# Softmax sums inverted in PSUM and spread by selection matmuls, with eight expert steps at another place

**Profiler page.** How to read it: one execution, slowest core, us unless ns; L and a number is a source line. 1 busy time by engine, 2 the same in 40 slices (tenths; PEclk the granted TensorE clock), 3 DMA queues, 4 the chain that set the end, 5 groups by cost and what they waited for, 6 DMA issues and landing times.

```text
span 3171.0 us, 47901 instructions
## 1 busy us (share of the span) xinstructions
PE 2887.6 (91%) x16000; PEld 1603.7 (51%) x16000; DVE 2643.7 (83%) x7469; ACT 608.5 (19%) x969; POOL 1160.1 (37%) x1061
## 2 busy tenths in 40 slices
PE   7999989999899998899988999989989899899970
PEld 3664446644466444664456544564446644466430
DVE  5259888898878988799887989879897898878998
ACT  0331023210231113210132101321013210232000
POOL 1005623155322544126440273404633056231565
PEclk9999999999999999999999999999999999999995
DMA  4115844267433674237742475525844168442664
GB/s 153 41 54 191 265 140 128 80 205 246 139 119 113 202 243 126 91 126 230 238 136 69 144 257 187 151 62 175 273 160 140 60 204 277 139 134 86 203 179 123
DMA packets 214517, 498.56 MB, mean 157 GB/s; under 512 B 90000, under 2 KB 91408, under 8 KB 212208
## 3 DMA queue, kind: packets, MB, share of 16 engines
q0 software_dynamic: 150016, 281.21, 29.3%
q1 hardware_dynamic: 64240, 214.08, 19.8%
HBM read 734.14 MB, written 8.39 MB: 234 GB/s over the span
## 4 chain that ended last, share of the span: by engine, by line
PE 69%; DVE 18%; issue 6%; ACT 2%; DMA 2%; POOL 1%; DVEq 0%; SPq 0%; POOLq 0%; ACTq 0%
PE T L656 12%; PE OM L656 12%; PE S L667 12%; DVE nmax L922 4%; PE OM L597 4%; PE OM L625 4%; PE T L625 3%; PE T L597 3%; PE T L433 3%; PE OM L559 3%; DVE rowsG L1056 2%; PE OM L566 2%; DVE y3odd L1076 2%; PE S L533 2%; DVE nmax L917 2%
## 5 line engine op out<-in xcount | busy, mean ns | idle before, releaser
L1277 POOL DMA_INDIRECT rowsG<-table_dram,idx x1024 | 1127.2, 1101 | 1586.9 <-DVE y L1076 702.7
L1056 DVE CUSTOM_DVE_ANT_0 rowsG<-rowsG,x 128x512 f32<-128x512 f32 x1024 | 669.3, 689 | 112.4 <-DMA rowsG<-table_dram,idx 86.9
L667 PE MATMUL S<-ring,qT 128*128 128x512 f32 x1024 | 460.4, 592 | 0.4 <-DVE qT L1171 0.4
L656 PE MATMUL T<-actT,ring 128*128 128x512 f32 x1024 | 450.7, 593 | 0.0
L656 PE MATMUL OM<-actT,ring 128*128 128x512 f32 x1024 | 449.9, 592 | 0.0
L1076 DVE SCALAR_TENSOR_TENSOR y<-rowsG,gvalid,y 128x512 f32<-128x512 f32 x488 | 363.2, 744 | 5.7
L1076 DVE SCALAR_TENSOR_TENSOR y3odd<-rowsG,gvalid,y3odd 128x512 f32<-128x512 f32 x480 | 357.2, 744 | 0.0
L667 PEld LDWEIGHTS S<-ring,qT 128*128 128x128 f32 x1024 | 194.4, 190 | 245.9 <-issue 244.0
L656 PEld LDWEIGHTS OM<-actT,ring 128*128 128x128 f32 x1024 | 194.6, 190 | 244.9 <-issue 244.7
L656 PEld LDWEIGHTS T<-actT,ring 128*128 128x128 f32 x1024 | 193.9, 190 | 242.0 <-issue 241.1
L433 PE MATMUL T<-xT,ring 128*128 128x512 f32 x512 | 234.3, 606 | 15.2 <-DMA ring<-pieces_dram 15.2
(11 more groups left out here) (193 smaller groups left out, 3870.9 us busy)
## 6 DMA issues: line engine op xcount, KB each, us to landing
ring<-pieces_dram SPq DMA_DIRECT2D x336, 512.0 KB, 5.1
rot<-actT SPq DMA_DIRECT2D x128, 128.0 KB, 2.3
rowsG<-table_dram,idx POOLq DMA_INDIRECT x1024, 4.8
xT<-x_feat_dram SPq DMA_DIRECT2D x8, 1024.0 KB, 8.1
xres<-x_tok_dram SPq DMA_DIRECT2D x8, 1024.0 KB, 10.9
out_dram<-y POOLq DMA_DIRECT2D x32, 256.0 KB, 2.7
ctxT<-ctx_feat_dram SPq DMA_DIRECT2D x8, 240.0 KB, 11.7
bo_all<-rows_dram SPq DMA_DIRECT2D x2, 256.0 KB, 5.2
```

Of the source, the lines that this page charges most:

```text
L656: last = mm(gu_banks[k % 2][side], lhsT=w[:, c, (k % 2) * P:(k % 2 + 1) * P], rhs=actT[:, c, :], start=(c == 0), stop=(c == CC - 1))
L667: last = mm(accs[t], lhsT=hid[k % 2][:, t * P:(t + 1) * P], rhs=w, start=(k == 0), stop=(k == CHUNKS - 1))
L1056: return v.tensor_tensor_reduce(out=rowsG[:, g % SLOTS, 0:D], in0=rowsG[:, g % SLOTS, 0:D], in1=x2[:, t, :], scale=1.0, scalar=0.0, op0=AL ...
L1277: g.indirect_dma_start(out=rowsG[:, n % SLOTS, :], out_offset=None, in_=table, in_offset=bass.IndirectOffsetOnAxis(ap=idx[:, t, e:e + 1], ...
```

**Starting point.**

- median of 3 runs: 3170.67 us
- lowest, highest: 3169.25, 3177.58 us
- profiled execution, its own time: 3172.77 us
- its span: 3171.0 us
- PE busy: 2887.6 us (91%), 16000 instructions
- DVE busy: 2643.7 us (83%), 7469 instructions
- ACT busy: 608.5 us (19%)
- POOL busy: 1160.1 us (37%)
- chain that ended last: PE 69%, DVE 18%, issue 6%, ACT 2%, DMA 2%

**Computes.**

```python
def attn(q, k, v):                          # 16 heads of 32
    s = einsum('bhqd,bhkd->bhqk', q, k) * SCALE + mask
    return einsum('bhqk,bhkd->bhqd', softmax(s), v)

x = layernorm(x + attn(rope(x@Wq.T), rope(x@Wk.T), x@Wv.T) @ Wo.T + bo)
x = layernorm(x + attn(x@Wq2.T + bq, ctx@Wk2.T + bk, ctx@Wv2.T + bv) @ Wo2.T + bo2)
scores, indices = product_key_top8(x @ Wfq.T, keys)      # 4 heads, 8 rows each
w = silu(einsum('btd,bthkd->bthk', x, down_embed[indices])) * softmax(scores)
x = layernorm(silu(x@Wg.T) * (x@Wu.T) @ Wd.T + einsum('bthk,bthkd->btd', w, up_embed[indices]))
```

**Change tried.** The reciprocal now reads the whole bank M (128x512) as soon as the last sums are in it, and writes it to `zsum`. Four matmuls with constant selection matrices take from `zsum` the row of each head and spread it to the head's 32 rows: both transposes, the widening and the copy of M fall away. The rows without a sum have no longer zeros in them: the constant `ones` has ones in its further columns too, so that the inverse of every row is finite. Of the deferred steps, four leave the first four places of the self attention's maxima (one step each instead of two), four leave the cross attention's scores (4, 4, 3, 2 instead of 5, 5, 4, 3), and the place behind the fourth norm of self attention has 16 instead of 8. In the projection behind each norm the fourth transpose is issued one group of matmuls earlier.

```diff
 PLACES = ([2]
           + [0, 2]
-          + [2, 2, 2, 2, 2, 2, 2, 2, 2, 2, 2, 0]
+          + [1, 1, 1, 1, 2, 2, 2, 2, 2, 2, 2, 0]
           + [4, 4, 4, 4, 4, 4, 4, 4, 4, 4, 4, 3]
           + [2]
-          + [0, 0, 0, 8]
+          + [0, 0, 0, 16]
           + [0, 0, 0, 0]
-          + [5, 5, 4, 3]
+          + [4, 4, 3, 2]
           + [2]
           + [2, 2, 1, 1])
...
-            def turn_sums(b, n):
-                pe.wait_ge(z_taken, at(b, 2, n + 1))
-                for t in range(TT):
-                    last = nc.tensor.transpose(T[:, 0, t * P:(t + 1) * P], zsum[:, t * P:(t + 1) * P], identf[:, :])
-                last.then_inc(zt_done, 1)
-
             def spread_sums(b, n):
+                pe.wait_ge(rinv_ready, at(b, 2, n + 1))
                 for c in range(CC):
-                    for t in range(TT):
-                        if c == 0 and t < 2:
-                            pe.wait_ge(wide_ready, at(b, 4, 2 * n + t + 1))
-                        if c == 0 and t >= 2:
-                            pe.wait_ge(wide_copied, at(b, 4, 2 * n + t - 1))
-                        last = nc.tensor.transpose(accs[c][:, t * P:(t + 1) * P], wide[:, t, c * P:(c + 1) * P], identf[:, :])
-                    last.then_inc(spread_done, 1)
+                    mm(accs[c], lhsT=sel[:, c, :], rhs=zsum, start=True, stop=True).then_inc(spread_done, 1)
...
             def project_out(b, n):
+                if n % TT == 0:
+                    pe.wait_ge(o_taken, at(b, 8, n + CC))
...
                 for j in range(CC):
                     project_part(b, first, piece, done, j, 1)
-                turn_norm(b, first + 3)
+                    if j == 2:
+                        turn_norm(b, first + 3)
...
             def take_out(b, n):
-                if n % CC == CC - 1:
-                    copy(zsum, M[:, :]).then_inc(z_taken, 1)
                 copy(attnT[:, n % CC, :], O[:, :]).then_inc(o_taken, 1)
-
-            def widen_sums(b, n):
-                act.wait_ge(rinv_ready, at(b, 2, n + 1))
-                for t in range(2, TT):
-                    copy(wide[:, t, :]..., rinv[:, t, :, :]...).then_inc(wide_copied, 1)
...
             def invert_sums(b, n):
-                dve.wait_ge(zt_done, at(b, 2, n + 1))
-                sums_ = T[:, 0].rearrange("p (t h k) -> p t h k", t=TT, h=2 * PAIRS)[:, :, :, 0:CC]
-                v.reciprocal(rinv[:, :, :, :], sums_.rearrange("p t h c -> p t c h")).then_inc(rinv_ready, 1)
-                for t in range(2):
-                    dve.wait_ge(rinv_ready, at(b, 2, n + 1))
-                    v.tensor_copy(wide[:, t, :]..., rinv[:, t, :, :]...).then_inc(wide_ready, 1)
+                dve.wait_ge(pv_done, at(b, ATT_STEPS, SELF_STEPS if n == 0 else ATT_STEPS))
+                v.reciprocal(zsum, M[:, :]).then_inc(rinv_ready, 1)
...
+            link(v.tensor_scalar(ones[:, 2 * CC - 1:HD + CC - 1], ones[:, 2 * CC - 1:HD + CC - 1], 1.0, None, ALU.add))
+            for c in range(CC):
+                link(v.tensor_copy(sel[:, c, :].rearrange("p (h k) -> p h k", k=HD),
+                                   identf[:, :].rearrange("p (h k) -> p h k", k=HD)[:, :, c:c + 1]
+                                   .to_broadcast([P, 2 * PAIRS, HD])))
```

More of the change, by code:

```diff
@@ L219, in decoder_layer @@
         qk0 = actT[:, 0:2]
-        wide = vp[:, TT * D:2 * TT * D].rearrange("p (t f) -> p t f", t=TT)
         k2T = sb("k2T", [P, CC, LKV])
@@ L236, in decoder_layer @@
         nmaxT = sb("nmaxT", [P, N], BF16)
-        rinv = sb("rinv", [P, TT, CC, 2 * PAIRS])
+        sel = sb("sel", [P, CC, P])
         stats = sb("stats", [P, 6])
@@ L290, in decoder_layer @@
         rot_in = [sem("rot_in0"), sem("rot_in1")]
-        proj_done, a_done, nmt_done, s_done, pv_done, zt_done = (sem(n) for n in (
-            "proj_done", "a_done", "nmt_done", "s_done", "pv_done", "zt_done"))
+        proj_done, a_done, nmt_done, s_done, pv_done = (sem(n) for n in (
+            "proj_done", "a_done", "nmt_done", "s_done", "pv_done"))
         spread_done, oproj_done, xt_done, kv2_done, q2_done = (sem(n) for n in (
@@ L296, in decoder_layer @@
         qk0_ready, v_ready, k2_ready, p_ready = sem("qk0_ready"), sem("v_ready"), sem("k2_ready"), sem("p_ready")
-        nmt_ready, o_taken, z_taken, xt_ready, q2_ready = (sem(n) for n in (
-            "nmt_ready", "o_taken", "z_taken", "xt_ready", "q2_ready"))
+        nmt_ready, o_taken, xt_ready, q2_ready = (sem(n) for n in (
+            "nmt_ready", "o_taken", "xt_ready", "q2_ready"))
         qf_ready, sim_ready, gate_ready = sem("qf_ready"), sem("sim_ready"), sem("gate_ready")
@@ L302, in decoder_layer @@
         nparts_ready, rinv_ready = sem("nparts_ready"), sem("rinv_ready")
-        wide_ready, wide_copied = sem("wide_ready"), sem("wide_copied")
         y_ready, xn_ready, v2_ready, hid_ready = sem("y_ready"), sem("xn_ready"), sem("v2_ready"), sem("hid_ready")
@@ L705, in batch @@
                 project_k2(b)
-                turn_sums(b, 0)
                 spread_sums(b, 0)
@@ L717, in batch @@
                 values(b, ATT_STEPS - 1)
-                turn_sums(b, 1)
                 spread_sums(b, 1)
@@ L767, in take_out @@
                 act.wait_ge(pv_done, at(b, ATT_STEPS, KINDS * (n + 1) if n < CC else SELF_STEPS + n - CC + 1))
-                if n % CC == CC - 1:
-                    copy(zsum, M[:, :]).then_inc(z_taken, 1)
                 copy(attnT[:, n % CC, :], O[:, :]).then_inc(o_taken, 1)
-            def widen_sums(b, n):
-                act.wait_ge(rinv_ready, at(b, 2, n + 1))
-                for t in range(2, TT):
-                    copy(wide[:, t, :].rearrange("p (h d) -> p h d", h=H),
-                         rinv[:, t, :, :].rearrange("p c h -> p (c h)").unsqueeze(2).to_broadcast([P, H, HD])
-                         ).then_inc(wide_copied, 1)
             def take_maxima(b, n):
@@ L830, in batch @@
                 last.then_inc(k2_ready, 1)
-                widen_sums(b, 0)
                 silus(DIVIDED)
@@ L848, in batch @@
                 silus(FIRST_CROSS + CC - 1)
-                widen_sums(b, 1)
                 silus(CROSS_DIVIDED)
@@ L933, in invert_sums @@
             def invert_sums(b, n):
-                dve.wait_ge(zt_done, at(b, 2, n + 1))
-                sums_ = T[:, 0].rearrange("p (t h k) -> p t h k", t=TT, h=2 * PAIRS)[:, :, :, 0:CC]
-                v.reciprocal(rinv[:, :, :, :], sums_.rearrange("p t h c -> p t c h")).then_inc(rinv_ready, 1)
-                for t in range(2):
-                    dve.wait_ge(rinv_ready, at(b, 2, n + 1))
-                    v.tensor_copy(wide[:, t, :].rearrange("p (h d) -> p h d", h=H),
-                                  bc(rinv[:, t, :, :].rearrange("p c h -> p (c h)"), 2, [P, H, HD])).then_inc(wide_ready, 1)
+                dve.wait_ge(pv_done, at(b, ATT_STEPS, SELF_STEPS if n == 0 else ATT_STEPS))
+                v.reciprocal(zsum, M[:, :]).then_inc(rinv_ready, 1)
             def divide(b, n):
```

**Forecast.** PE bounds most of a batch, DVE the head and both attention ends. +1.3 + 0.8 - 2.8 - 1.3 = -2.0 us in seven batches, about -1 us in the first: -15 us, 3156 us, range 3140 to 3175.

**Effect.** Slower: a run takes 0.65% more time than it did.

| | before | after |
|---|---|---|
| median | 3170.81 us | 3191.6 us |
| lowest, highest of 6 | 3169.25, 3177.58 us | 3186.21, 3196.69 us |
| ratio, 95% interval | | 1.0065 (1.0051 to 1.0078) |
| profiled execution's span | 3171.0 us | 3189.5 us |

What follows compares the result with a forecast made beforehand.

Steps and rivals of the forecast that it cites:

- The first batch, put at -1 us: First of the eight batches: forecast to gain about 1 us, against 2.0 us in each of the seven others.
- The reciprocal takes some 3.35 us: DVE's reciprocal over 512 elements: estimated at 3.35 us, from about 6.3 ns an element at 8 and 64 elements.
- Self attention loses 1.3 us: End of self attention: reciprocal starts at 1268.3 and ends at 1271.7, projection at 1275.1 instead of 1273.77: +1.3 us a batch.
- Cross attention loses 0.8 us: End of cross attention: DVE idles until the last sums, reciprocal ends at 1337.3, the low clock's loss stays: +0.8 us.
- Four steps leave the DVE-bound head: Head of a batch, rope and maxima: four deferred steps fewer at about 0.7 us each, -2.8 us a batch.
- Eight steps behind the last norm cost nothing: Eight more steps behind the last norm fit into DVE's idle 8.50 us, at no cost.
- The earlier transpose gives 0.69 us twice a batch: Fourth transpose issued earlier hides PE's wait of 0.69 us, twice a batch: -1.3 us.
- The strongest way to lose: DVE reaches both sums as late as before; projection 3.3 and 3 us later, +2.2 us a batch, 3186 us; slower 0.11.

**Why the prediction was wrong.**

**The main cause.** The reciprocal over the whole bank, 3.35 us on DVE, stands between the last sums and PE's spread, where DVE needed 0.56 us for its 128x64 reciprocal before. PE idled for 2.5 us in self attention and 3.5 us in cross attention because of it, and behind 13 of these 15 waits the clock was granted at half speed for 3.4 us or more, so that the four spreading matmuls took 5.4 us instead of 3.7 us. With a plain copy in the reciprocal's place (which leaves the division out) and all else as in the change the kernel took 3136.2 us instead of 3191.6. With the old inversion and the moved steps and transpose kept it took 3138.4 us; with the new inversion alone 3249.2 us. The 53 us between the change and its version with the old inversion are those between the last sums and the first projection: 24 us at the end of self attention and 29 us at the end of cross attention; the other stages cancel.

The end of cross attention makes the sum. Against the old way with DVE on time, as it was in the first batch, the spread started 1.0 us later (3.48 instead of 2.48 us after the last sums), the four matmuls to the projection's start were 1.35 us longer at the upper clock (3.54 instead of 2.19 us), and the low clock cost 1.7 us: 4.0 us. In self attention the same terms come out (6.28 instead of 5.31 us, 3.54 instead of 2.19 us, 1.7 us), but there it took two things to make the wait. PE projects the context's keys for 3.8 us behind the last sums, which is longer than the reciprocal; but DVE began it only 2.9 us after the last sums, behind deferred steps. In the first batch, which has none, it began 0.07 us after them, PE did not wait, and this end was 0.46 us shorter than before. Whether fewer steps ahead of the reciprocal would have saved this end in the other batches was not run.

With useless matmuls in PE's wait the spreads ran at the upper clock and each end that had been at the low clock was 1.7 us shorter (2.7 us in one, where the low stretch had been longer), so the idle time is what brings the low clock there. That kernel as a whole was slower (3199.0 us): PE stopped for 3.3 to 4.7 us at the head of six of seven rounds of the loop. The cause of these stops stays open.

**Point by point**, for an ordinary batch (mean of seven, us):

| term | forecast | measured |
|---|---|---|
| end of self attention | +1.3 | +3.5 |
| end of cross attention, with the clock in the projection behind it | +0.8 | +0.9 |
| four steps out of the head | -2.8 | -1.3 |
| earlier fourth transpose, projections else | -1.3 | -2.4 |
| cross maxima | 0 | +0.4 |
| MLP | 0 | +1.4 |
| sum | -2.0 | +2.5 |

Of the 4.5 us between the sums, 2.2 us lie at the end of self attention, 1.5 in the head, 1.4 in the MLP, 0.4 in the cross maxima and 0.1 at the end of cross attention; the projections gave 1.1 us more than forecast. The first batch, put at -1 us, came out at +0.9 us.

- *The reciprocal takes some 3.35 us.* Right: 3352 ns. The growth by element from 8 and 64 elements held up to 512.
- *Self attention loses 1.3 us: the reciprocal starts 2.0 us after the last sums, and the spread takes 3.4 us.* This is the step that failed: it lost 3.5 us. Two of its terms missed. The reciprocal started 2.9 us after the last sums, 0.9 us later than forecast. PE's wait grew from 1.11 to 2.52 us, and the clock then fell where it had not before: 1.7 us in five of seven batches, 1.2 us in the mean. The remaining 0.1 us is the spread, 3.54 us to the projection's start. The end thus lost about 4 us in the five batches and 2.3 us in the two where the clock did not fall at this place. The low clock had been seen in cross attention and carried into the sum there as a loss that stays; that a longer wait would bring it to self attention was missed.
- *Cross attention loses 0.8 us.* Right in the mean, 0.9 us, but not in each batch: 0.5 us in five of them, 1.4 and 2.3 us in the two others. The loss to the clock did not simply stay: the low stretch lasted 6.8 us in those five before and 3.4 us after, in the last batch the other way round. And it was set against a kernel in which DVE came late. By difference, the moved steps alone were worth 1.5 us a batch there (the version with the old inversion gained 13.5 us at this end in all, of which the transpose alone had 3.0 us), and the reciprocal ate that. In the first batch, where DVE had been on time before, the end lost 4.0 us.
- *Four steps leave the DVE-bound head: -2.8 us.* Half of it: 10.4 us in the launch instead of 19.6. Why is open; the version with the old inversion gained the same there (10.3 us), so it does not come from the inversion.
- *Eight steps behind the last norm cost nothing.* Right: DVE's idle time ahead of the cross maxima fell from 8.5 to 1.6 us, and the maxima were not delayed by it. The 1.0 us that the cross maxima lost in four batches goes with a low stretch of the clock.
- *The earlier transpose gives 0.69 us twice a batch.* Right and more: 0.89 us at the projection behind self attention, in every batch, in a kernel with this alone (3165.3 us). The rest of the 1.2 us that each projection gained came with the new inversion, 0.3 us with it alone.
- *Nothing was forecast for the MLP.* It grew by 9.7 us, as in the versions without the new inversion (7.4 and 10.8 us). PE waits there for DVE's product (5.6 us instead of 0.4), which would fit an MLP with little reserve on DVE. It was 7 to 11 us longer in four of the six versions, and at most 2 us in the two others (the inversion alone, and useless matmuls at both ends). Each number is of one execution, and why it differs was not settled.
- *The strongest way to lose was named as DVE reaching the sums as late as before, with 3186 us.* The total was near by luck, the mechanism was another: DVE did come earlier, by 1.4 us in self attention and with 5.3 us to spare in cross attention, and the long reciprocal with the clock behind it cost the time all the same.

The Trainium skill, "VectorE: DVE Perf Modes", First, the fixed hardware budget, says that the reciprocal is an iterative divide that repeats in the pipe, unlike a simple operation. The trace agrees in the length: 3.35 us for 128x512 against 0.68 us for a copy of the same bank. "TensorE: Matmul & The Clock Gate" in the same skill, The HAM clock gate, says that an idle PE is run at half its clock and must work before it has the full one again; the trace agrees with 0.5 granted behind 13 of 15 waits of 2.5 and 3.5 us, and with 1.0 at all ends once the wait was filled.

**What to carry to other kernels.**

Price a replacement by the time from the last input to the first output, not by the instructions that it removes: here two rounds of transposes, a copy and the widening copies went, and one reciprocal over eight times the elements still made this time 3.48 us instead of 2.48 us. Ask as well what stands in the engine's queue ahead of the new instruction: where the reciprocal began at once beside 3.8 us of other work on PE it cost nothing, and 2.9 us later it made PE wait. Where PE has nothing else to do in a wait that grows, expect the lower clock behind it; in this kernel it cost 1.7 us behind most waits of 2.5 us, two thirds of the wait. And test the parts of a joint change apart: alone, one part here was worth -32 us and the other +78 us, together +21 us.

**What the runs showed of the hardware.**

Apart from the start and the end of a launch, the low clock came in stretches of 3.4 or 6.8 us. In them 16 small transposes took 3.80 instead of 2.35 us and four wide matmuls 5.40 instead of 3.70 us. The same wait of 2.5 us lowered the clock in five of seven batches and not in two, where a low stretch came later, in the cross maxima; with useless matmuls in the cross attention's wait alone it was two of seven. A DVE reciprocal grew with the elements of a row: 203 ns for 8, 553 ns for 64 and 3352 ns for 512, about 6.25 ns an element. A few more matmuls in the loop's body made PE stop for 3.3 to 4.7 us at the head of nearly every round, 39 to 41 us in the launch with what hung on it, more than the 23 to 27 us that they saved elsewhere.
